# The first block's keys and queries on three DMA queues, its projections on parts, and its bias add moved back

**Trace summary.** How to read it: one execution, slowest core, us unless ns; L and a number is a source line. 1 busy time by engine, 2 the same in 40 slices (tenths; PEclk the granted TensorE clock), 3 DMA queues, 4 the chain that set the end, 5 groups by cost and what they waited for, 6 DMA issues and landing times.

```text
span 465.0 us, 10797 instructions
## 1 busy us (share of the span) xinstructions
PE 435.8 (94%) x3199; PEld 347.0 (75%) x3199; DVE 269.5 (58%) x954; ACT 263.6 (57%) x740; POOL 145.8 (31%) x309
## 2 busy tenths in 40 slices
PE   6999998759899999999999999999999999999897
PEld 6999996436568777877777778678767877787676
DVE  3888888535525852775277437634763585266424
ACT  2544454336477648664865585567657764865370
POOL 5000000425422542362255315531542254235200
PEclk9999999997999999999999999999999999999999
DMA  8600000021021002101210120022002100200000
GB/s 200 134 0 0 0 0 1 25 68 27 1 61 28 19 15 67 39 0 37 52 30 0 45 51 22 0 51 51 17 0 59 42 0 13 68 22 1 15 4 18
DMA packets 14393, 14.95 MB, mean 32 GB/s; under 512 B 5426, under 2 KB 11412, under 8 KB 14372
## 3 DMA queue, kind: packets, MB, share of 16 engines
q1 hardware_dynamic: 14180, 14.30, 12.3%
q0 software_dynamic: 192, 0.39, 0.3%
HBM read 3.86 MB, written 1.57 MB: 12 GB/s over the span
## 4 chain that ended last, share of the span: by engine, by line
PE 74%; DVE 12%; ACT 5%; issue 5%; SPq 2%; DMA 1%; POOL 1%; DVEq 1%; ACTq 0%; POOLq 0%
PE F L1026 19%; PE T L984 9%; PE A L1005 8%; PE F L1042 4%; PE S L968 4%; PE F L1046 4%; PE F L1043 3%; PE S L970 3%; PE F L1022 3%; PE S L973 2%; DVE c L629 2%; DVE ig L627 2%; ACT tc_sb L471 2%; DVE pt_sb L457 1%; PE M L947 1%
## 5 line engine op out<-in xcount | busy, mean ns | idle before, releaser
L406 POOL TENSOR_SCALAR p_sb<-p_sb,rden 128x128 f32<-128x128 f32 (+1 forms) x192 | 79.3, 427 | 133.4 <-DVE rden L710 131.2
L1026 PE MATMUL F<-w_sb,hid 128*128 128x96 f32 x768 | 101.0, 276 | 0.0
L1026 PEld LDWEIGHTS F<-w_sb,hid 128*128 128x128 f32 x768 | 93.4, 192 | 5.9 <-issue 5.9
L518 ACT ACTIVATE p_sb<-S,nmax 128x128 f32<-128x128 f32 (+1 forms) x192 | 78.8, 425 | 17.4 <-DVE nmax L704 17.3
L704 DVE TENSOR_REDUCE nmax<-S 128x2 f32<-128x512 f32 (+1 forms) x80 | 50.7, 634 | 53.1 <-PE S L973 52.8
L457 ACT COPY pt_sb<-T 128x512 f32<-128x512 f32 (+1 forms) x48 | 26.4, 550 | 69.2 <-PE T L984 69.2
L564 ACT ACTIVATE hid<-F,b_sb 128x512 f32<-128x512 f32 x72 | 49.3, 686 | 8.2 <-PE F L1046 7.5
L1005 PE MATMUL A<-pt_sb,v_cur 128*32 128x128 f32 x576 | 44.2, 284 | 8.4 <-ACT pt_sb L457 4.5
L984 PE MATMUL T<-id_sb,p_sb 128*128 128x128 f32 x288 | 49.3, 290 | 1.4 <-POOL p_sb L406 1.4
L968 PE MATMUL S<-k_bd,q_st 96*128 96x384 f32 (+2 forms) x96 | 38.7, 410 | 4.8 <-DMA k_bd<-k_cur 3.8
L984 PEld LDWEIGHTS T<-id_sb,p_sb 128*128 128x128 f32 x288 | 30.9, 143 | 16.2 <-issue 14.1
(11 more groups left out here) (142 smaller groups left out, 793.8 us busy)
## 6 DMA issues: line engine op xcount, KB each, us to landing
k_bd<-k_cur SPq DMA_DIRECT2D x96, 32.0 KB, 2.0
q_st<-q_cur SPq DMA_DIRECT2D x28, 96.0 KB, 2.2
k_bd<-k_cur SPq DMA_DIRECT2D x96, 16.0 KB, 1.8
t_st<-t_cm SPq DMA_DIRECT2D x7, 192.0 KB, 2.4
out_y<-y_sb SPq DMA_DIRECT2D x7, 192.0 KB, 1.9
x_pad<-in_x SPq DMA_DIRECT2D x2, 612.0 KB, 9.0
w_sb<-in_w SPq DMA_DIRECT2D x1, 576.0 KB
hid<-in_w SPq DMA_DIRECT2D x1, 576.0 KB, 7.5
```

The lines of the kernel that those rows point to most:

```text
L406: last = nc.gpsimd.tensor_scalar(p, p, rden[:, u % 3, i:i + 1], 1.0, ALU.mult, ALU.mult)
L518: last = nc.scalar.activation(p_sb[:, u % 3, i * nk:(i + 1) * nk], S[u % 2][:, i * nk:(i + 1) * nk], ACT.Exp, bias=nmax[:, u % 3, i:i + 1] ...
L1026: last = mm(dst[:, e * C:(e + 1) * C], hid[:, c, s * TT:(s + 1) * TT], w2_sb[:, c], start=False, stop=(c == NCH - 1), skip_group_check=True)
```

**Starting point.**

| | before |
|---|---|
| median of 3 runs | 467.11 us (464.62 to 467.35) |
| the profiled execution | 466.77 us, span 465.0 us |
| mean granted TensorE clock | 0.992 |
| busy share of the span | TensorE 94%, weight loads 75%, VectorE 58%, ScalarE 57%, GpSimd 31% |
| chain that ended last, by engine | TensorE 74%, VectorE 12%, ScalarE 5%, issue 5%, SyncE's queue 2%, DMA 1% |
| key copies `k_bd<-k_cur` of a block on SyncE's queue | 12 of 32 KB (2.0 us from issue to landing) and 12 of 16 KB (1.8 us) |

**Task.**

```python
x = conv_lstm_rows(x)                     # 16 recurrent steps over image rows, plus a skip convolution
t = to_tokens(x)                          # 16 samples x 256 tokens x 96 channels
def attn(t):                              # 6 heads of size 16
    q, k, v = (einsum('btc,hcd->bhtd', t, W) for W in (Wq, Wk, Wv))
    s = where(causal, einsum('bhtd,bhsd->bhts', q, k) * 96**-0.5, NEG_INF)
    return concat_heads(softmax(s) @ v) @ Wp + bp
t = t + attn(layernorm(t))
t = t + moe(layernorm(t))                 # 4 experts, top 2, hidden size 384, exact gelu
```

**Patch.** The first block alone is changed. Its keys of heads 0 to 2 are issued by SyncE, those of heads 3 to 5 by GpSimd, its queries by ScalarE; before, SyncE issued all keys and GpSimd the queries. Copies that need only the high part are issued as soon as it is there, those with the remainder behind them. The transposes of a block wait for each sample's normalisation instead of all four. The projections run the two matmuls of each result that read the high part of x before the remainder of x is there. `residual(0)`, which adds the bias, moves on GpSimd from ahead of `x1_whole(0)` to behind its key copies. The `keep_clock` counts go from 5, 24 and 6 to 3, 16 and 3. `kbd_in_first` counts the first block's key copies of GpSimd.

```diff
--- before.py
+++ after.py
@@ -249,6 +249,7 @@
         q_in_first = [sem("q_in_first0"), sem("q_in_first1")]
         kbd_in = [[sem(f"kbd_in{a}{g}") for g in range(2)] for a in range(2)]
         y_out = sem("y_out")
+        kbd_in_first = sem("kbd_in_first")
         zeroed = sem("zeroed")
         w_dve = sem("w_dve")
         w_act = sem("w_act")
@@ -286,11 +287,38 @@
             else:
                 eng.wait_ge(q_in[g], 32 * n)
 
-        def load_queries(eng, g, taken):
-
-            for part in range(2):
+        def keys_taken(eng, n, a, g):
+
+            if (a, g) != (0, 1):
+                eng.wait_ge(kbd_in[a][g], KBD * (n + 1))
+            elif isinstance(n, int) and n == 0:
+                eng.wait_ge(kbd_in_first, KBD)
+            else:
+                eng.wait_ge(kbd_in[a][g], KBD * n)
+
+        def load_queries(eng, g, taken, parts=(0, 1)):
+
+            for part in parts:
                 eng.dma_start(as_f32(q_st[part * TRI:(part + 1) * TRI, g, :]),
                               as_f32(q_cur[g * TRI:(g + 1) * TRI, part, :])).then_inc(taken[g], 16)
+
+
+        def load_keys(eng, a, g, n=None):
+
+            taken = kbd_in_first if n is not None and (a, g) == (0, 1) else kbd_in[a][g]
+            cols = slice(a * 2 * TT, (a + 1) * 2 * TT)
+            if n is not None:
+                wait_alone(eng, khi_done, n + 1)
+            for below in ((True, False) if n is not None else (False, True)):
+                if n is not None and not below:
+                    wait_alone(eng, klo_done, n + 1)
+                for i in range(3):
+                    rows_h = slice((3 * g + i) * HS, (3 * g + i + 1) * HS)
+                    if below:
+                        dst, src = k_bd[TRI + i * HS:TRI + (i + 1) * HS, a, 0, g, i, :], k_cur[rows_h, 0, cols]
+                    else:
+                        dst, src = k_bd[i * HS:(i + 1) * HS, a, :, g, i, :], k_cur[rows_h, :, cols]
+                    eng.dma_start(as_f32(dst), as_f32(src)).then_inc(taken, 16)
 
 
         @block.sync
@@ -315,39 +343,25 @@
 
                 sp.dma_start(t_st[:], t_cm[:, bass.ds(n * BT, BT)]).then_inc(t_staged, 16)
 
-            def load_keys(a, g):
-
-                cols = slice(a * 2 * TT, (a + 1) * 2 * TT)
-                for i in range(3):
-                    h = 3 * g + i
-                    rows_h = slice(h * HS, (h + 1) * HS)
-                    upper, lower_ = slice(i * HS, (i + 1) * HS), slice(TRI + i * HS, TRI + (i + 1) * HS)
-                    sp.dma_start(as_f32(k_bd[upper, a, :, g, i, :]), as_f32(k_cur[rows_h, :, cols])
-                                 ).then_inc(kbd_in[a][g], 16)
-                    sp.dma_start(as_f32(k_bd[lower_, a, 0, g, i, :]), as_f32(k_cur[rows_h, 0, cols])
-                                 ).then_inc(kbd_in[a][g], 16)
-
             def store_y(n):
                 wait_alone(sp, comb, 16 * n + 16)
                 sp.dma_start(out[bass.ds(n, 1)].rearrange("a p s c -> p (a s) c"), y_sb[:]).then_inc(y_out, 16)
 
             def body(n, first=False, store=True, more=True):
                 if first:
-                    sp.wait_ge(klo_done, 1)
-                    load_keys(0, 0)
-                    load_keys(0, 1)
+                    load_keys(sp, 0, 0, n)
                 else:
                     wait_alone(sp, scores_ready, NU * n)
                     wait_alone(sp, qlo_done, n + 1)
                     load_queries(sp, 0, q_in)
                     load_queries(sp, 1, q_in)
                     wait_alone(sp, klo_done, n + 1)
-                    load_keys(0, 0)
-                    load_keys(0, 1)
+                    load_keys(sp, 0, 0)
+                    load_keys(sp, 0, 1)
                 if store:
                     store_y(n - 2)
-                load_keys(1, 0)
-                load_keys(1, 1)
+                load_keys(sp, 1, 0)
+                load_keys(sp, 1, 1)
                 if more:
                     wait_alone(sp, tt_ready, n + 2)
                     stage(n + 2)
@@ -436,11 +450,9 @@
 
             pool.wait_ge(w_in, 16 * N_WIN)
             rstd1(0)
+            x1_whole(0)
+            load_keys(nc.gpsimd, 0, 1, 0)
             residual(0)
-            x1_whole(0)
-            pool.wait_ge(qlo_done, 1)
-            load_queries(nc.gpsimd, 0, q_in_first)
-            load_queries(nc.gpsimd, 1, q_in_first)
             body(0, first=True)
             with pool.Fori(1, NBLK - 1) as n:
                 body(n)
@@ -548,9 +560,9 @@
                 heads_out(n, SPB - 1, first)
                 if not last:
 
-                    for per_sample in kbd_in:
-                        for taken in per_sample:
-                            act.wait_ge(taken, KBD * (n + 1))
+                    for a in range(2):
+                        for g in range(2):
+                            keys_taken(act, n, a, g)
                     for g in range(2):
                         queries_taken(act, n, g)
                     take_q(n + 1)
@@ -571,6 +583,12 @@
             take_x1(0)
             take_k(0)
             take_q(0)
+            act.wait_ge(qhi_done, 1)
+            for g in range(2):
+                load_queries(act, g, q_in_first, parts=(0,))
+            act.wait_ge(qlo_done, 1)
+            for g in range(2):
+                load_queries(act, g, q_in_first, parts=(1,))
             nc.scalar.copy(b2t[:], b2_sb[:]).then_inc(w_act, 1)
             act.wait_ge(w1_in, 16)
             nc.scalar.copy(w1hi[:], w1raw).then_inc(w_act, 1)
@@ -929,8 +947,8 @@
                 last.then_inc(tt_ready, 1)
 
             def channels_first(n):
-                pe.wait_ge(xh_done, 4 * n + 4)
                 for s in range(SPB):
+                    pe.wait_ge(xh_done, 4 * n + s + 1)
                     last = nc.tensor.transpose(M[0:C, s * TT:(s + 1) * TT], xh[:, s], id_sb[:])
                 last.then_inc(xt_ready, 1)
 
@@ -958,7 +976,7 @@
                 if u < 2:
                     queries_taken(pe, n, u)
                 if t == 0:
-                    pe.wait_ge(kbd_in[a][h0 // 3], KBD * (n + 1))
+                    keys_taken(pe, n, a, h0 // 3)
                 dst = S[u % 2][:, 0:nh * nk].rearrange("p (h k) -> p h k", k=nk)
                 ts = slice(s * TT, (s + 1) * TT)
                 for g in range(h0 // 3, (h0 + nh - 1) // 3 + 1):
@@ -1125,15 +1143,19 @@
             keep_clock(20)
             pe.wait_ge(t0_done, 1)
             channels_first(0)
-            keep_clock(5)
+            keep_clock(3)
             pe.wait_ge(w_dve, W_QK)
+            pe.wait_ge(x1hi_done, 1)
+            for dst, cols in ((S[1], slice(C, 2 * C)), (S[0], slice(0, C))):
+                mm(dst[0:C, :], whi[:, cols], x1hi[:], start=True, stop=False)
+                mm(dst[0:C, :], wlo[:, cols], x1hi[:], start=False, stop=False)
             pe.wait_ge(x1lo_done, 1)
-            project_k(0)
-            project_q(0)
+            for dst, cols, ready in ((S[1], slice(C, 2 * C), k_ready), (S[0], slice(0, C), q_ready)):
+                mm(dst[0:C, :], whi[:, cols], x1lo[:], start=False, stop=True).then_inc(ready, 1)
             project_v(0)
-            keep_clock(24)
+            keep_clock(16)
             scores(0, 0)
-            keep_clock(6)
+            keep_clock(3)
             scores(0, 1)
             body(0, first=True)
             with pe.Fori(1, NBLK - 1) as n:
```

**Forecast.** The prediction took the fill ahead of the first block as the bound, ending last in the second scores matmul's wait for a key. Its terms: 467.1 - 3.1 (second row maximum) - 0.4 (clock) = 463.6 us, range 460.2 to 466.2.

**After the run.** The edit hardly moved the run time (-0.43%).

| | before | after |
|---|---|---|
| median of 22 runs each | 466.68 us (464.35 to 467.37) | 464.26 us (461.85 to 467.02) |
| ratio after / before | | 0.9957, 95% interval 0.9939 to 0.9975 |
| profiled execution | 466.77 us, span 465.0 us | 465.41 us, span 463.4 us |
| mean granted TensorE clock, profiled execution | 0.992 | 0.985 |

The kernel became 0.4% faster; the interval of the ratio stands for a gain of 1.2 to 2.8 us, and the medians differ by 2.4 us. That is less than 1% and clear of the runs' scatter. The profiled execution of after, at 465.41 us, is one of its slower ones.

The account below looks back on a forecast made before the run.

Parts of the forecast that it names:

- 3.1 us at the second row maximum of the first block: Fill ahead of the first block: VectorE's second row maximum starts at 97.8 instead of 100.94, saving 3.1 us.
- 0.4 us of better clock: First block, 101 to 110 us: TensorE may stay at 2.4 GHz without the key waits; 0.4 us counted.
- three gains upstream: Ahead of the first scores: bias add, transposes and projections together make the parts ready 1.4 us earlier.
- 0.65 us from the bias add: First block's normalisation on VectorE: 1.06 us instead of 1.71 without the GpSimd bias add beside it, 0.65 us.
- about 0.4 from the transposes: First block: transposes start per sample, a gain of about 0.4 us (estimate).
- about 0.3 from the projections: First block: projections start from the high part first, a gain of about 0.3 us.
- the split of expert weights and bias: VectorE, ahead of the first row maximum: its end moves 1.2 us, from 94.62 to 95.8, behind four query issues.
- a little under even: First block: the odds given to TensorE staying at 2.4 GHz once 4 us of key waits are gone.
- up to 3: First block, 101 to 110 us: what TensorE staying at 2.4 GHz would be worth, up to 3 us more.
- strongest way to the other side: Fewer fillers: clock falls earlier, for two stretches; 3.4 us more cancel the 3.1, time 467.5 us; no chance of its own.

**Why the prediction was right, and which steps of it missed.**

The forecast was 463.6 us from 467.1, a gain of 3.5 us in two terms: 3.1 us at the second row maximum of the first block (the VectorE operation that first needs the scores of the second attention unit) and 0.4 us of better clock. Measured were 464.26 us against 466.68, a gain of 2.4 us by the medians. The first term held and the second did not; that the result is still inside the range owes something to luck, as is said below.

The main cause of the outcome: the keys, queries and projections of the first block are ready earlier, so that its second row maximum starts 2.76 us sooner counted from the layernorm's reciprocal root (3.03 us on the profile's clock). The first block keeps this: the ninth unit's row maximum comes 2.82 us sooner, and at 432 us, in the last block, the gain on the profile's clock is 2.99 us. There the profiled execution of the kernel after lost 1.6 us at half clock, which the one before did not.

Most of the gain in the timed runs comes with the three queues: with them alone, and everything else as before, the kernel took 464.08 us, 0.9960 of the time before, where the whole change has 0.9957. With the earlier parts and the moved bias add alone it took 465.98 us, 0.9998 of it (0.9972 to 1.0024), so of these alone no gain is shown. Runs with the clock up nearly throughout say the same in finer steps: before 465.1 to 465.4 us (3 runs, mean 465.3), with the queues alone 463.4 to 464.3 (6 runs, mean 463.9), and with the whole change and 24 and 6 filler matmuls 461.4 to 463.0 (8 runs, mean 462.1). That is 1.4 us for the queues and 1.8 for the rest, 3.2 us together, near the 2.76 of the trace. These are few runs of different series, and the granted clock doesn't order the runs of the kernel before: 15 of 55, at 0.992 or 0.993, took 464.1 to 464.9 us, less than its three at full clock. In the eight profiled executions the reciprocal root itself, ahead of which the kernels do not differ, started anywhere from 82.4 to 83.8 us. What sets that, and how much of the scatter is due to it, stays open.

**Where the 3.1 us come from.** The prediction named three gains upstream, 1.4 us together: 0.65 us from the bias add, about 0.4 from the transposes and about 0.3 from the projections. From the reciprocal root to ScalarE's copy of the transposed x it took 3.58 us before and 2.53 after, 1.05 us less for the first two; to its copy of the keys it took 5.97 and 4.66 us, 1.31 us less for all three. The parts and the bias add alone brought the second row maximum 1.40 us forward. The queues alone brought 0.2 us in a profiled execution that had its half clock on the projections, and about 1.5 us with that taken off (an estimate). The sum of 2.9 is near the whole 2.76 us. Mechanism and size were right.

**What then ends last.** The prediction said that not the keys but the split of expert weights and bias into high parts and remainders, on VectorE, would bound the first row maximum, since ScalarE starts its part of it only behind four query issues of 2.6 us. The chain of the kernel after runs exactly so: issues from 88.66 to 91.2 us, ScalarE's copy of the bias (`b2t`) at 91.24, the split, the row maximum at 96.12. The prediction had the split end at 95.8 and it ended at 96.1.

**The step that missed in part: 0.65 us for the bias add.** It was right for the normalisation, which took 1.05 us in the kernel after instead of 1.71. That the add would slow whatever else VectorE does beside it was not seen. Behind the key transfers it runs from 92.06 to 93.06 us, beside the subtraction `b2l`, the first step of the split, which took 1.70 us instead of 0.48. `b2l` is on the chain now. VectorE would have had to wait for ScalarE's copy of the weights (`w1hi`), which ended at 93.13, anyway; the step behind it (`w1lo`) came at 93.81. So some 0.65 us of the gain were lost again a few steps on. Held back until the first row maximum, the add left `b2l` at 0.55 us. That brought the row maximum no further, as then the first scores ended last: they waited for their keys and ran at half clock, which made them 0.56 us longer.

In the three places where a VectorE operation met the add it ended soon behind it. Before, the add ended at 85.16 us and the first of four normalisations, 0.99 us long where the others took 0.32, some 0.06 us later. In the kernel after the add ended at 93.06 and `b2l` at 93.48; in the kernel with the parts alone the add ended at 94.01 and `b2hl`, the last step of the split, 1.26 us long instead of 0.61, at 94.42. The Trainium skill, "SBUF — State Buffer", section "Who interferes with whom", states that a VectorE instruction with two SBUF inputs contends with a GpSimd instruction that reads SBUF, and that the second to issue blocks until the first is done. The ends agree with a VectorE operation held up until the add is nearly done. They don't show that it was blocked for the whole of it: 0.42 us is less than the 0.48 and 0.61 us of `b2l` and `b2hl` by themselves, and the record of `b2l` begins at 91.78, ahead of the add's.

**The step that missed: the clock.** The prediction counted 0.4 us of gain, holding it "a little under even" that TensorE would stay at 2.4 GHz now that 4 us of key waits were gone. It did not stay there in any of the 22 runs of the kernel after: none had a granted clock above 0.996. In the profiled one the clock fell at 95.2 us, ahead of the first heads' work instead of in the middle of it, stayed at 1.2 GHz for 10.2 us instead of 6.8, and fell again in the last block for 3.4 us. What TensorE did before the first fall: from 89 to 94 us it was busy for 2.93 us, where the kernel before was busy for all 5.00.

What this cost: from the second to the ninth row maximum before took 16.46 us and after 16.40, and three other kernels, with full clock there, 14.5; no key transfer is on the chain in this stretch, so the difference is the clock's. So in the first block the clock cost 2.0 us before and 1.9 after. The gain of this term was nothing instead of 0.4, and with full clock it would have been 2.0 us and not "up to 3". The prediction had no reason why a longer stretch should cost no more than a shorter one; that it didn't is luck. The last block then cost 1.6 us more.

The fillers that were taken out have a part in it. They are 8 matmuls ahead of the first scores and 3 ahead of the second. With 24 and 6 of them instead of 16 and 3, and nothing else changed, 8 of 12 runs kept a clock of 0.999 or more, the median was 462.41 us, and the ninth row maximum came 1.96 us sooner. Taking them out saved nothing: with 24 and 6 the first scores started 12.2 us behind the reciprocal root instead of 11.6 and still waited for a key, and the row maximum that needs them waited for the split and started 13.1 us behind it in both. Of all kernels with the whole change, those with 24 or 31 fillers had the clock at 0.999 or more in 14 of 24 runs and those with 16 in 1 of 43. How much time that is worth in the median is less sure. The kernel whose bias add was held back kept 16 and 3 fillers and still took 462.24 us; its 3.4 us at half clock, from 94.5 us on, did not lengthen the way from the second to the ninth row maximum (14.50 us).

"With fewer fillers the clock falls earlier and for two such stretches instead of one", the prediction's strongest way to the other side, described much of what happened, though the second stretch came in the last block. It gave this a price of 3.4 us beyond what the clock cost before. In the profiled pair it was 1.6 us: 1.9 and 1.6 us of the kernel after against 2.0 before. So the change stayed faster.

**The late stretch.** The prediction did not look past the first block. In the profiled execution 1.6 us went in the last block, whose order of work the change doesn't touch: from 428.69 to 434.74 us before and from 425.70 to 431.75 us after the chains have the same pieces of the same length, with the same waits of TensorE for copies. Before, the clock stayed up behind them; what had changed was the moment, by 3 us. Fillers in those waits kept the clock up in that stretch, but the median fell by 0.3 us only and the ratio to before did not change (0.9956), so what the late stretch costs in the timed runs isn't shown. The kernels with 24 or 31 fillers showed no late stretch in their one profiled execution each. The Trainium skill, "TensorE: Matmul & The Clock Gate", section "What's actually happening", says of the clock that the point of its transition varies from run to run; the runs here agree: in two kernels that are the same up to 420 us it fell at 95.2 and at 96.2 us.

**What to carry to other kernels.**

A wait that is shortened by better transfers is still a wait: the work that only keeps the clock up has to be counted anew against when the data land (here 94.4 us), not cut by feel. Here it cost nothing as long as it ended before them: with 31 fillers the second row maximum stood where it stood with 16. An operation that is moved because it slows its neighbour has to be followed to its new neighbour; look there for rows that have grown (`b2l`, 0.48 to 1.70 us). Where the clock can fall, one profiled execution isn't enough to size a part of a change: compare from a common event to a second one behind the stretch at half clock (here 14.5 us at full clock against 16.4), and look at the granted clocks of the timed runs beside their median. The length of a stretch at half clock is not its cost: 6.8 us cost 2.0 in the kernel before, 10.2 us cost 1.9 in the kernel after, and 3.4 us cost nothing where they lay ahead of the second row maximum.

**What the runs showed of the hardware.**

- Two executions of the same stream of instructions differ in where the clock falls. The kernel after and the one with fillers in the last block are the same up to 420 us, yet one had half clock from 95.2 to 105.4 us, the other from 96.2 to 103.0 us.
- The stretches at half clock measured in the profiled executions were about 3.4, 6.8 and 10.2 us long.
- A GpSimd add of 128x384 elements (1.0 us) lengthened three different VectorE operations that it met: the first `xh` from 0.32 to 0.99 us, `b2l` from 0.48 to 1.70, `b2hl` from 0.61 to 1.26.
- With three queues busy, from issue to landing a key copy of both parts (32 KB) took 2.6 us on GpSimd's queue, one of SyncE's 2.0, a query copy (96 KB) on ScalarE's 3.0 (medians); before, SyncE's took 2.0 us too. In the kernel with the bias add held back SyncE's sixth copy took 2.91 us on the chain where the twelfth took 2.26 before. The gain of three queues is in the issues that run side by side, not in the single transfer.
